# Exact landing waits, constants added through scaled rows, and a table split per sort batch on ScalarE and VectorE

### What is the reference?

```python
def gcn_conv(x, W, b, row, col, num_nodes):
    h = x @ W
    # every node gets an edge to itself
    deg = segment_sum(ones, col_sl, num_segments=num_nodes)
    dinv = rsqrt(maximum(deg, 1.0))
    norm = dinv[row_sl] * dinv[col_sl]
    msg = h[row_sl] * norm[:, None]
    out = segment_sum(msg, col_sl, num_segments=num_nodes)
    return out + b
h1 = gcn_conv(emb, W1, b1, row, col, 25000)      # 64 -> 128 features
lookup = gcn_conv(h1, W2, b2, row, col, 25000)   # 128 -> 64 features
return lookup[input]                             # 512 x 200 rows of 64
```

### What was edited?

The wait of TensorE on a gather becomes exact: the place list carries, in the last place of each visit batch, the number of gather batches that it needs, and SyncE counts the landings of both semaphores into one. The first table is split in the sort batches, a slice of 4 tiles in each, by casts of ScalarE and subtractions of VectorE, in 4 buffers. The second table is scaled with one multiplication by dinv squared, and its parts go through 4 buffers; its low part is written by VectorE's subtraction. The constants of both layers are added to `acc` by 196 small VectorE instructions in each round, before the last chunk of round 1 and before the visits of round 2. The last scaling is one multiplication, shared by VectorE (two quarters), ScalarE (one) and GpSimd (one).

```diff
-RECIPROCAL = (1 << 16) // RINGT + 1
+RECIPROCAL = (1 << 18) // RINGT + 1
...
+SPLITS = 4
+LOOPED = 11
+SLICE = SPLITS * BT
...
-            if isinstance(b, int) and b == GB - 1:
+            if b == GB - 1:
                 return gathered[2], TILE_BATCH * (r * CHUNKS + c + 1)
-            return (lambda i, x: (gathered[x], i * TILE_BATCH + TILE_BATCH * ((r * CHUNKS + c) * PER_CHUNK + 1)))(*b)
+            return gathered[b % 2], TILE_BATCH * ((r * CHUNKS + c) * PER_CHUNK + b // 2 + 1)
...
         def scale_lookup(eng, q, step):
 
             part = acc[:, q * QT:(q + 1) * QT, :]
-            done = 2 * q if step is lookup_scaled else 0
             eng.tensor_tensor(part, part, dinv[:, q * QT:(q + 1) * QT].unsqueeze(2).broadcast_to([P, QT, FEAT]),
                               ALU.mult).then_inc(step, 1)
-            eng.wait_ge(step, done + 1)
-            eng.tensor_tensor(part, part, b2_rep[:, :].unsqueeze(1).broadcast_to([P, QT, FEAT]),
-                              ALU.add).then_inc(step, 1)
...
+            def write_first():
+                for s in range(GROUPS):
+                    sp.wait_ge(part_lo, s + 1)
+                    sp.dma_start(table_v[0][:, s * BT:(s + 1) * BT, :],
+                                 split[:, s % SPLITS, 0:BT, :, :].rearrange("p t c f -> p t (c f)")).then_inc(first_written[s % SPLITS], 16)
...
+            def count_landings(r):
+                for c in range(CHUNKS):
+                    for b in range(GB):
+                        sp.wait_ge(*landed(r, c, b))
+                        sp.sem_inc(landed_of[r], P)
+            write_first()
+            count_landings(0)
+            for p in range(PIECES):
+                sp.wait_ge(part_lo, GROUPS + p + 1)
+                sp.dma_start(table_v[1][:, p * PT:(p + 1) * PT, :],
+                             split[:, p % SPLITS, :, :, :].rearrange("p t c f -> p t (c f)")).then_inc(second_written[p % SPLITS], 16)
+            count_landings(1)
...
             for q in range(4):
-                if q < 3:
-                    sp.wait_ge(lookup_scaled, 2 * (q + 1))
+                if q < 2:
+                    sp.wait_ge(lookup_scaled, q + 1)
+                elif q == 2:
+                    sp.wait_ge(act_scaled, QT)
                 else:
-                    sp.wait_ge(pool_scaled, 2)
+                    sp.wait_ge(pool_scaled, 1)
...
-            def pool_piece(i, b):
-                pool.wait_ge(emb_scaled, i * 7 + (4 + 3 * b + 2))
-                if not isinstance(i, int):
-                    pool.wait_ge(table_written[b], i * 16)
-                pool.sem_inc(waits_passed, 1)
-                done = i * (2 * PARTS) + b * PARTS
-                pool.tensor_copy(split[:, b, :, 0, :], piece_of(i, b)).then_inc(part_step, 1)
-                pool.wait_ge(part_step, done + 1)
-                pool.sem_inc(waits_passed, 1)
-                pool.tensor_tensor(rest[:, b, :, :], piece_of(i, b), split[:, b, :, 0, :], ALU.subtract).then_inc(part_step, 1)
-                pool.wait_ge(part_step, done + 2)
-                pool.sem_inc(waits_passed, 1)
-                pool.tensor_copy(split[:, b, :, 1, :], rest[:, b, :, :]).then_inc(part_step, 1)
-                pool.wait_ge(part_step, done + 3)
-                pool.sem_inc(waits_passed, 1)
-                pool.tensor_tensor(rest[:, b, :, :], rest[:, b, :, :], split[:, b, :, 1, :], ALU.subtract).then_inc(part_step, 1)
-                pool.wait_ge(part_step, done + 4)
-                pool.sem_inc(waits_passed, 1)
-                pool.tensor_copy(split[:, b, :, 2, :], rest[:, b, :, :]).then_inc(part_lo, 1)
-            for b in range(2):
-                pool_piece(0, b)
-            with pool.Fori(1, PAIRS) as i:
-                for b in range(2):
-                    pool_piece(i, b)
...
             for r in range(2):
-                if r == 1:
-                    with pool.Fori(0, PAIRS) as i:
-                        for b in range(2):
-                            pool.wait_ge(part_hi, i * 2 + (b + 1))
-                            pool.tensor_tensor(rest[:, b, :, :], piece_of(i, b), split[:, b, :, 0, :],
-                                               ALU.subtract).then_inc(rest_hi, 1)
-                for b in range(2):
-                    pool.wait_ge(table_written[b], 16 * PAIRS * (r + 1))
+                if r == 0:
+                    for b in range(SPLITS):
+                        pool.wait_ge(first_written[b], 16 * len(range(b, GROUPS, SPLITS)))
+                else:
+                    for p in range(PIECES):
+                        pool.wait_ge(part_hi, GROUPS + p + 1)
+                        pool.tensor_tensor(rest[:, p % SPLITS, :, :], tiles_of(p), split[:, p % SPLITS, :, 0, :],
+                                           ALU.subtract).then_inc(rest_hi, 1)
+                    for b in range(SPLITS):
+                        pool.wait_ge(second_written[b], 16 * len(range(b, PIECES, SPLITS)))
...
+                for p in range(PIECES + 2):
+                    if p < PIECES:
+                        act.wait_ge(scaled, p + 1)
+                        if p >= SPLITS:
+                            act.wait_ge(second_written[p % SPLITS], 16 * (p // SPLITS))
+                        act.copy(split[:, p % SPLITS, :, 0, :], tiles_of(p)).then_inc(part_hi, 1)
+                    if p >= 2:
+                        act.wait_ge(rest_hi, GROUPS + p - 1)
+                        act.copy(split[:, (p - 2) % SPLITS, :, 1, :], rest[:, (p - 2) % SPLITS, :, :]).then_inc(part_mid, 1)
...
+            def first_hi(i, b):
+                act.wait_ge(emb_scaled, i * SPLITS + (b + 3))
+                if not (isinstance(i, int) and i == 0):
+                    act.wait_ge(first_written[b], i * 16)
+                act.copy(split[:, b, 0:BT, 0, :], acc[:, bass.ds(i * SLICE + b * BT, BT), :]).then_inc(part_hi, 1)
+            def first_mid(i, b):
+                act.wait_ge(rest_hi, i * SPLITS + (b + 1))
+                act.copy(split[:, b, 0:BT, 1, :], rest[:, b, 0:BT, :]).then_inc(part_mid, 1)
...
+                for first, by in ((first_hi, 1), (first_mid, 2)):
+                    if isinstance(i, int):
+                        if 0 <= i * SPLITS + k - by < GROUPS:
+                            first(*divmod(i * SPLITS + k - by, SPLITS))
+                    else:
+                        first(i + (k - by) // SPLITS, (k - by) % SPLITS)
...
+            act.wait_ge(visits_added, 2 * BATCHES * W8 + CREDIT)
+            for t in range(2 * QT, 3 * QT):
+                act.activation(acc[:, t, :], acc[:, t, :], ACT.Copy, scale=dinv[:, t:t + 1]).then_inc(act_scaled, 1)
...
-            def open_visits(r, c, b, g):
+            needed = pe.alloc_register("needed")
+            def load_places(r, g):
 
                 pe.load(place_of, visits[1:2, bass.ds((g - r * BATCHES) * W8, W8)])
-                if b is not None:
-                    pe.wait_ge(*landed(r, c, b))
+                pe.reg_alu(needed, place_of[W8 - 1], (1 << 15) - P, ALU.bitwise_and)
+                pe.reg_alu(place_of[W8 - 1], place_of[W8 - 1], P - 1, ALU.bitwise_and)
+            def wait_landed(r):
+                pe.wait_ge(landed_of[r], needed)
...
+            def both(s, g, more=True):
+                load_places(0, g)
                 if more:
                     rank_before(s + 1)
+                wait_landed(0)
...
-            def scale_piece(i, b):
-                part = piece_of(i, b)
-                by = dinv[:, bass.ds((i * 2 + b) * PT, PT)].unsqueeze(2).broadcast_to([P, PT, FEAT])
-                n = i * 4 + 2 * b
-                dve.tensor_tensor(part, part, by, ALU.mult).then_inc(scale_step, 1)
-                dve.wait_ge(scale_step, n + 1)
-                dve.tensor_tensor(part, part, c_rep[:, :].unsqueeze(1).broadcast_to([P, PT, FEAT]),
-                                  ALU.add).then_inc(scale_step, 1)
-                dve.wait_ge(scale_step, n + 2)
-                dve.tensor_tensor(part, part, by, ALU.mult).then_inc(scaled, 1)
...
+            step(dve.tensor_tensor(dtmp[:, :], dinv[:, :], dinv[:, :], ALU.mult))
+            step(dve.tensor_tensor(deg[:, :], deg[:, :], dinv[:, :], ALU.mult))
+            def add_constant(r, row, added):
+                dve.wait_ge(visits_added, added + CREDIT)
+                with dve.Fori(0, NB) as n:
+                    for k in range(BT):
+                        tile = acc[:, bass.ds(n * BT + k, 1), :].rearrange("p a f -> p (a f)")
+                        dve.scalar_tensor_tensor(tile, row[:, :], deg[:, bass.ds(n * BT + k, 1)], tile, ALU.mult,
+                                                 ALU.add).then_inc(constant_added, 1)
+                dve.wait_ge(constant_added, (r + 1) * NT)
...
+                for p in range(PIECES + 3):
+                    if p < PIECES:
+                        dve.tensor_tensor(tiles_of(p), tiles_of(p), dtmp[:, p * PT:(p + 1) * PT].unsqueeze(2).broadcast_to([P, PT, FEAT]),
```

(135 more changed lines are left out.)

25 lines of the change are left out of this document (9 added, 16 removed).

### Where does the old version spend its time?

One profiled execution on the slowest core, in us unless ns is written; L12 is line 12 of the kernel. 1 busy time (PEld: TensorE's weight loads), 2 busy tenths in 40 slices (PEclk: granted clock), 3 DMA queues, 4 the chain that ended last, 5 costly groups with the idle time before them and its releaser, 6 DMA issues.

```text
span 7051.3 us, 202882 instructions
## 1 busy us (share of the span) xinstructions
PE 4032.9 (57%) x60793; PEld 3060.8 (43%) x60794; DVE 4449.7 (63%) x12754; ACT 2004.7 (28%) x5160; POOL 4661.7 (66%) x4819
## 2 busy tenths in 40 slices
PE   7977787888888888745245655654645645000000
PEld 5643355555555555645245544644644645000000
DVE  8988898999999999744755655655655655200000
ACT  0036677677777777422300000000000000000000
POOL 0012477777777777777377777777777775677777
PEclk9988999999999999866666766766766767555555
DMA  0001111111111111111111111111111111111111
GB/s 16 0 20 47 38 38 39 40 38 38 40 38 38 40 38 38 40 39 38 65 39 39 39 39 39 40 39 39 39 39 39 39 39 31 70 52 56 53 52 51
DMA packets 167940, 282.13 MB, mean 40 GB/s; under 512 B 79516, under 2 KB 79526, under 8 KB 167264
## 3 DMA queue, kind: packets, MB, share of 16 engines
q0 software_dynamic: 151040, 219.19, 14.6%
q1 hardware_dynamic: 12976, 54.75, 2.0%
q10 hardware_dynamic: 3760, 6.16, 0.3%
HBM read 227.84 MB, written 51.96 MB: 40 GB/s over the span
## 4 chain that ended last, share of the span: by engine, by line
POOL 41%; issue 23%; PE 16%; DVE 10%; DMA 7%; DVEq 2%; ACT 0%; POOLq 0%; SPq 0%; ACTq 0%
POOL scratch L399 30%; POOL acc L434 11%; PE ps L567 9%; DMA scratch<-table,source 6%; PE ps L639 6%; DVE acc L1006 3%; DVE late L985 2%; DVE late L996 2%; DVE place_i L963 1%; PE ps L692 1%; DVEq L1004 1%; DVE picked L957 0%; DVEq L996 0%; DMA scratch<-edge_index 0%; DVE acc L282 0%
## 5 line engine op out<-in xcount | busy, mean ns | idle before, releaser
L399 POOL DMA_INDIRECT scratch<-table,source x3920 | 3753.7, 958 | 1275.0 <-issue 1163.1
L639 PE MATMUL ps<-scratch,late 128*128 x52800 | 2753.5, 214 | 1496.6 <-DMA scratch<-table,source 1366.8
L639 PEld LDWEIGHTS ps<-scratch,late 128*128 128x128 f16 x52800 | 2495.0, 112 | 2012.4 <-issue 1771.1
L1006 DVE TENSOR_TENSOR acc<-acc,ps 128x256 f32 x4400 | 1816.1, 413 | 1273.2 <-PE ps L639 1239.7
L996 DVE TENSOR_SCALAR late<-ramp,target 128x512 f16<-128x512 f16 x3850 | 1382.0, 359 | 111.7 <-PE ps L639 87.2
L491 ACT ACTIVATE late<-prt_onehot,scratch 125x128 f16<-125x128 f16 x4000 | 1216.7, 387 | 465.9 <-DVE prt_onehot L814 360.3
L567 PE MATMUL ps<-late 125*128 125x440 f16 x4000 | 1072.9, 359 | 234.3 <-DVE late L985 220.8
L434 POOL DMA_INDIRECT acc<-lookup,ask_i x800 | 754.9, 944 | 268.0 <-issue 243.5
L985 DVE TENSOR_SCALAR late<-ramp,tcol 125x440 f16<-125x440 f16 x2000 | 714.7, 364 | 0.1
L502 ACT ACTIVATE late<-distance,one_col 128x512 f16<-128x512 f16 x550 | 396.9, 722 | 523.3 <-PE ps L639 487.7
L368 POOL CAST scratch<-acc 128x896 bf16 (+1 forms) x14 | 15.2, 1087 | 686.2 <-DVE acc L1085 686.2
(11 more groups left out here) (131 smaller groups left out, 1035.0 us busy)
## 6 DMA issues: line engine op xcount, KB each, us to landing
scratch<-table,source POOLq DMA_INDIRECT x3920
out<-acc SPq DMA_DIRECT2D x40, 640.0 KB, 3.0
table<-scratch SPq DMA_DIRECT2D x28, 672.0 KB, 3.4
acc<-lookup,ask_i POOLq DMA_INDIRECT x800, 2.4
lookup<-acc SPq DMA_DIRECT2D x4, 1568.0 KB, 5.1
late<-embT ACTq DMA_DIRECT2D x47, 128.0 KB, 2.6
scratch<-edge_index SPq DMA_DIRECT2D x2, 976.6 KB
ask_i<-r_input SPq DMA_DIRECT2D x1, 400.0 KB, 17.2
```

The source lines that it names most:

```text
L399: pool.indirect_dma_start(out=place, out_offset=None, in_=table[r], in_offset=bass.IndirectOffsetOnAxis(ap=source[:, t:t + 1], axis=0)).th ...
L639: last = pe.matmul(visit_ps[k][:, n * FEAT:(n + 1) * FEAT], target_onehot[:, k, n * P:(n + 1) * P], row[:, part * FEAT:(part + 1) * FEAT], ...
L1006: dve.tensor_tensor(dst, dst, visit_ps[k].rearrange("p (n f) -> p n f", f=FEAT), ALU.add).then_inc(visits_added, 1)
```

### What were the times without the change?

| what | value |
|---|---|
| time, median of 3 | 7057.31 us |
| the profiled execution: its own time, and the span of its profile | 7053.06 us, 7051.3 us |
| GpSimd busy | 4661.7 us (66%) |
| VectorE busy | 4449.7 us (63%) |
| TensorE matmuls busy | 4032.9 us (57%) |
| ScalarE busy | 2004.7 us (28%) |
| chain that ended last, by engine | POOL 41%, issue 23%, PE 16%, DVE 10%, DMA 7% |
| first gather of the first round starts | 817.20 us |
| VectorE busy, 1400 to 2800 us | 1318.43 of 1400 us |
| subtraction of a piece on GpSimd (L393), second table | 14 of 2.46 us mean, idle 96.1 us before them |
| scaling of a piece on VectorE (L845) | 12 of 1.08 us mean |
| cast of a piece on ScalarE (L478, L481, L484) | 42 of 0.94 us mean |
| subtraction of a piece on VectorE (L855) | 14 of 1.47 us mean |
| scaling of the sort's embedding batch on VectorE (L1085, 128x256) | 0.42 us |

### What did the forecast say?

GpSimd's gathers were taken to set the chain, so only work before a round's first gather or after its last counted: 25 - 64 - 45 - 20 = -104 us, giving 6953 us, 8 times in 10 between 6915 and 6995.

### What happened to the run time?

Change in run time: -2.3%.

The kernel after takes 6897.55 us (median of 4, 6897.09 to 6897.8) against 7059.11 us before (median of 4, 7053.2 to 7062.15): a ratio of 0.9772, with a 95% interval of 0.9755 to 0.9789. The profiled execution after has a span of 6895.6 us; the one before, 7051.3 us, was near the fastest of that kernel, so the two profiles lie a little closer together than the medians.

The account below looks back on a forecast made before the run.

Parts of the forecast that it names:

- The added work in the sort: Sort of the first chunk: two more VectorE subtractions and two casts per batch, half to two thirds of 0.8 us on path, +25 us.
- The removal of GpSimd's pieces: Sort of the first chunk: GpSimd's pieces leave, but were not what the sort waited for; no gain counted.
- The rate of the gathers: Gathers of both rounds: 3920 of 0.96 us with 0.3 us of issue between them; the rate stays.
- TensorE's exact waits on the gathers: End of each round: about one of six visit batches left; 42 us after the last landing becomes about 10, -64 us.
- The making of the second table: Between rounds: 93 us until round 2's first gather becomes 48, set by GpSimd's 14 subtractions of 2.46 us, -45 us.
- The last scaling and its stores: End of round 2: 42 us becomes 22 without the additions and with ScalarE's help, -20 us.
- The 392 small additions of the constants: During the gathers: about 0.2 us each, 40 us a pause, within some 80 us of ring slack; nothing on path.
- Additions of over 1 us each: Both 230 us pauses outlast the ring, gathers stall some 150 us twice, about 7250 us; slower by over 0.2%: 0.04.

### Why the forecast of 6953 us missed 6898 us

The kernel became 162 us faster, 104 us were forecast, and the main cause of the difference is GpSimd's hold on VectorE in the sort of the first chunk. The gain is the sum of four parts: GpSimd's work on the first table leaves the sort (61.5 us, less some 15 us for the work added there), TensorE no longer runs six visit batches behind each round's last gather (59 us), the second table is made in a shorter loop (36 us), and the last scaling is shared (16 us). The first part was forecast at nothing.

The forecast took GpSimd's pieces in the sort for free, because no engine of the sort waited for them. With GpSimd's five operations on each piece cut from 896 to 64 columns in the old kernel, and the sort otherwise as it was, the first gather started 61.5 us earlier and the kernel took 7004.85 us instead of 7054.59. With all five put back into the new kernel, their results unused, the first gather started 83.8 us later and the kernel took 6980 us instead of 6898. The trace of before had the rows that tell it. The column one-hot of VectorE (L985) took 436 ns in the mean over the sort and 0.32 to 0.34 us where GpSimd was idle (328 ns in the mean after the change). Batches with a GpSimd piece took 9.2 us, those without 5.82. And VectorE's 125 busy us of 150, from which the forecast started, contain the time in which it was held.

The Trainium skill states the rule behind this in "SBUF — State Buffer", section "Who interferes with whom": GpSimd's only read and write ports are VectorE's second pair, and whoever comes first keeps the pair for a whole instruction. By the same section of the Trainium skill, a VectorE instruction contends for it in a two-port mode, or when both of its inputs lie in SBUF and the GpSimd instruction reads SBUF. The traces agree: all 56 column one-hots that started beside a GpSimd operation in the old kernel's sort ended 0.13 us after it, a subtraction of two SBUF inputs took 1.15 us beside a cast and 0.42 us elsewhere, and the product whose first input is in PSUM is 566 to 567 ns with GpSimd busy or idle. That the one-hot runs in a two-port mode is not shown by any run here.

Point by point:

- The added work in the sort was forecast at +25 us: two VectorE subtractions and two ScalarE casts in each batch. With the splitting left out the first gather came 15.3 us earlier and the kernel was 18 us faster. The sign and the mechanism were right. The term was half again too large: half to two thirds of 0.8 us over 49 batches is 20 to 26 us, and the batch grew by 0.33 us (6.15 us against 5.82), which is 16 us.
- The removal of GpSimd's pieces was forecast at 0 and is -61.5 us. This is the failed step. The one-hots' own time fell by 44 us (160.4 to 125.2 us for the column one-hots, 27.0 to 17.8 for the block one-hots), and by the batches' lengths in the old trace the hold cost 48 us. Another 12 us stand in six batches behind a piece, at whose start TensorE ran for 7 us at a mean clock of 0.51 to 0.76, and VectorE waited for it. This split is read from the trace; no run isolated it.
- The rate of the gathers was forecast to stay, and it does: 2522.3 and 2522.5 us in round 1, 2476.9 and 2476.3 us in round 2.
- TensorE's exact waits on the gathers were forecast at -64 us, by leaving about one visit batch behind a round's last gather in place of six, and brought -59.1: 45.8 to 16.2 us and 46.0 to 16.5 us from the last gather to the next stage. With the old rule put back into the new kernel both distances are 46 us again and it takes 6983 us instead of 6898. Another 26.6 us of that are a loss among the gathers of round 1, which waited for source lists at the starts of chunks, as they did not in the old kernel. That run also put the wait back ahead of TensorE's work on the next chunk's sort, and what of the two cost the 26.6 us stays open.
- The making of the second table was forecast at -45 us and brought -35.7: 57.5 us instead of 48. GpSimd's 14 subtractions were sized well (2.42 us each, 34 us), but they were taken to follow one another in 35 us and spread over 47 (3313.88 to 3361.05 us). GpSimd waits for ScalarE's casts between them, and ScalarE in turn waits 21.9 us for stores to free one of the four buffers. The hold is there too, and in both directions: VectorE's subtraction takes 2.17 us in the mean and 1.08 us with GpSimd idle, and GpSimd's takes 2.31 us beside a multiplication of VectorE that had started first and 1.88 us in the last turn, where there is none. The form groups of this pass after, a turn of its loop, which takes 3.7 us, and the last subtraction of GpSimd:

```profile
L380 POOL TENSOR_TENSOR scratch<-acc,scratch 128x896 f32<-128x896 f32 x14 | 33.7, 2419 | 30.9 <-ACT scratch L465 30.9
L871 DVE TENSOR_TENSOR scratch<-scratch 128x896 bf16<-128x896 f32 x14 | 30.2, 2165 | 3.1 <-ACT scratch L468 3.0
L866 DVE TENSOR_TENSOR acc<-acc,dtmp 128x896 f32<-128x896 f32 x14 | 19.9, 1440 | 0.0
```

```profile
3336.55 1.08 DVE L866 TENSOR_TENSOR acc<-acc,dtmp 128x896 f32<-128x896 f32 x1
...
3337.05 2.31 POOL L380 TENSOR_TENSOR scratch<-acc,scratch 128x896 f32<-128x896 f32 x1 [1.38 <-ACT scratch L465]
3337.85 2.47 DVE L871 TENSOR_TENSOR scratch<-scratch 128x896 bf16<-128x896 f32 x1 [0.22 <-ACT scratch L468]
...
3339.79 0.94 ACT L465 CAST scratch<-acc 128x896 bf16<-128x896 f32 x1 [1.97 <-DMA table<-scratch]
...
3359.17 1.88 POOL L380 TENSOR_TENSOR scratch<-acc,scratch 128x896 f32<-128x896 f32 x1 [1.38 <-ACT scratch L465]
```

- The last scaling and its stores were forecast at -20 us and brought -16.3: ScalarE's 49 scalings took 11.8 us and the two of VectorE 12.0 us beside GpSimd's 8.68 us.
- The 392 small additions of the constants were forecast at 0.2 us each and off the path. They come 0.25 us apart, 49 us for each round, and the gathers of both rounds took as long as before:

```profile
L859 DVE SCALAR_TENSOR_TENSOR acc<-c_rep,deg,acc x196: 271/280/318, 2849.2 to 2897.8; 128x64 f32 x196
L859 DVE SCALAR_TENSOR_TENSOR acc<-b_rep,deg,acc x196: 272/280/315, 3370.6 to 3419.2; 128x64 f32 x196
```

The sum of the forecast terms is -104 us; with the sort at -44.3 us in place of +25 and the other terms as measured it is the -155.7 us of the spans. Additions of over 1 us each, named as the strongest way to a slower kernel, did not happen. The gathers and the small additions came out about as forecast, and the other four terms were each off by 4 to 10 us; the time fell below the forecast range because of the term that was put at nothing.

### What carries over to other kernels?

An engine that nobody waits for can still be on the critical path, through what it holds: before an idle-looking engine's work is taken for free, compare the mean time of the same instruction of its neighbour with and without it (here 436 against 328 ns), and the distance of the loop's turns in both cases (9.2 us against 5.82). Work of GpSimd next to a VectorE-paced loop can be worth moving even at the price of more VectorE instructions: here 0.84 us a batch was added and 5.82 + 0.33 us took the place of 7.1. A wait that is conservative by a few batches showed no cost in the old kernel while the gathers set the pace (2522.3 us with it, 2522.5 us without), and 59 us once the gathers had ended. It is not free for that reason alone: put back into the new kernel it came with 26.6 us among the gathers as well.

### What did the runs show that was not expected?

- One GpSimd operation after another does not shut VectorE out: between two of them one or two VectorE instructions pass. So five GpSimd operations of 7 us in all lengthen their batch by 3.4 us in the kernel before, and by 5.2 us in the kernel after with the same five operations put back, where each batch has two more VectorE subtractions. Whether these are the reason was not tested.
- A stretch in which TensorE was busy for 4.16 of 8 us was followed by 7 us at a clock of 0.54, with TensorE busy throughout; the stretch after that had 1.00 again. Seven of 13 such pieces had no lower clock behind them. With GpSimd's operations cut to 64 columns the clock of the sort was 0.98, with all of them in the new kernel 0.85.
- ScalarE was unmoved by the same overlap: in the sort of the kernel before its column scalings took 388 ns beside a GpSimd operation and 387 ns otherwise.
